# Causal attention inside a fused eight-layer program: two experts side by side on the array, and the four heads run as one stream

## The chip, the cores and the metric

One Trainium2 chip, one of its cores. The engines that matter here are TensorE (PE, matmuls; its weight loads are listed as PEld), VectorE (DVE), ScalarE (ACT) and GpSimd (POOL). The metric is the device time of one execution in microseconds (us), the median of several executions.

## What is computed

The program runs four graph layers and four expert layers on a `[4096, 128]` tensor. The change touches one of them, the second expert layer, which is a causal attention with 4 heads of width 32 over all 4096 positions. Each head has 4 query experts that share one key and one value projection:

```python
sx = einsum('bsh,ndh->bnsd', x, hl_w) + hl_b            # 4 heads of width 32
pad = sx == 0
q = einsum('bnsd,neod->bneso', sx, wq)                  # 4 experts per head
k = einsum('bnsd,nod->bnso', sx, wk)
v = einsum('bnsd,nod->bnso', sx, wv)
scores = einsum('bnesd,bntd->bnest', q, k) * d ** 0.5 + causal
att = softmax(scores, axis=-1)
qkv = where(pad, 0.0, einsum('bnest,bntd->bnesd', att, v))
gs = softmax(einsum('bnsf,nef->bnse', out, gate_w) + gate_b)   # out: the 4 experts side by side
mixed = einsum('bnsed,bnse->bnsd', out.reshape(b, nh, s, ne, d), gs)
hn = layernorm(mixed + sx, ln_g, ln_b)
```

After that come a small feed-forward network per head and a norm, in another stage that the change leaves alone.

## The kernel before

`second_expert_layer` fills constants (`attention_constants`), normalises and transposes `x` (`norm_stage`), and then runs `heads_stage`. The 4096 queries of a head are cut into 8 groups of 512 (index `sg`), each of 4 tiles of 128; the keys are cut in the same way. A unit is one expert and one query group. In the kernel before, a hardware loop runs over the 4 heads, and each turn of it has three parts, one after the other:

1. Projections. For each of the 8 groups: the head's slice `sx` (L1548), four queries and the key as fp16 splits (L1561), value and `sx` in natural layout (L1566). ACT takes the high halves out of PSUM (L1685), DVE subtracts for the low halves (L1781).
2. Attention, in an order that class `Schedule` writes out: expert by expert, and in each expert the 8 groups. The events are
   - M, one block of scores of 128 queries by up to 512 keys on PE (L1590, on the diagonal with a mask, L1594), of which DVE takes the row maximum (L1796);
   - T, which turns the negated maxima of a unit (split into three fp16 parts on POOL, L1733 to L1739) into rows on PE (L1601), so that they are three further rows of the query operand (copied by ACT, L1701);
   - E, scores transposed, 128 keys by 512 queries, for two key tiles (L1617, mask L1620), of which ACT takes the exponential (L1709);
   - A, the product with the values in fp32 (L1632), 64 columns wide. The even key tile goes to the lower and the odd one to the upper half of the array's columns. ACT copies the sums out (L1693);
   - O, a matmul with the constant `pick` that adds both halves and turns them back (L1642), after which DVE divides (L1807, L1811) and masks (L1814);
   - G and H, transposes and gate matmuls once a group's fourth expert is through.
   
   The maxima run ahead of E by a lead of 22 blocks that grows to 42; A runs 4 to 5 pairs behind E. M, T, O, G and H share a ring of three PSUM banks: PE may write a bank when its use three places earlier has been read.
3. The gate's softmax, the weighted mix, and the head's norm on DVE over all 32 tiles at once (`softmax_rows`, `norm_rows`).

In the text below a round is one E event with its A event: two score blocks, one exponential, two value products, and on average two M blocks. There are 288 rounds in a head and 1152 in all, before and after.

## Time and profile before

| | us |
|---|---|
| median of 3 runs (5557.07 to 5578.58) | 5566.79 |
| profiled execution, own time | 5579.0 |
| its span, first to last instruction | 5577.2 |
| `heads_stage` in that span | 1284 to 4032, 2748 |
| PE busy in the span | 4720.0 (85%) |
| DVE, ACT, POOL busy | 3733.0, 2625.5, 157.1 |

The profile records one execution. A matmul's end is modelled, so a long run of busy PE is not by itself PE at its peak; distances between starts tell more.

### The profile page before, as it was taken

How to read it: one execution, taken by the hardware profiler on the slowest of the kernel's cores; microseconds unless marked ns; L12 is line 12 of the kernel's file. 1: busy time of each engine (PE TensorE's matmuls, PEld its weight loads, DVE VectorE, ACT ScalarE, POOL GpSimd, SP SyncE). 2: the span in 40 equal slices, each digit the busy share in tenths (PEclk: the TensorE clock that was granted, in tenths of full speed). 3: DMA queues.
4: the chain of work that ended last, by engine and by line, in shares of the span. 5: the costliest groups of instructions: out<-in, count | busy, mean ns of one | idle time of the engine just before them, and what ended most of it. 6: DMA issues, size and time to landing. Idle time of an engine off the chain costs nothing. (4 is left out here: it accounts for less than half of the span.)

```text
span 5577.2 us, 86441 instructions
## 1 busy us (share of the span) xinstructions
PE 4720.0 (85%) x28912; PEld 2810.8 (50%) x28912; DVE 3733.0 (67%) x5746; ACT 2625.5 (47%) x3083; POOL 157.1 (3%) x550
## 2 busy tenths in 40 slices
PE   6686958887999979998899979999737886785999
PEld 2375748873333333333333333334326885475776
DVE  8886558877666476664766647666458995787444
ACT  1164446765555445554455545555315564464222
POOL 0000000000000000000000000000000000001000
PEclk9898979998999989999899988999858998897999
DMA  0192014420000000000000000000004430193000
GB/s 23 75 346 80 0 76 151 150 105 4 1 1 1 1 1 1 1 1 1 1 1 1 1 1 1 1 1 1 1 0 181 165 135 12 51 352 110 0 0 15
DMA packets 36124, 286.34 MB, mean 51 GB/s; under 512 B 5989, under 2 KB 16797, under 8 KB 19197
## 3 DMA queue, kind: packets, MB, share of 16 engines
q1 hardware_dynamic: 35837, 282.82, 13.7%
q8 instruction: 143, 2.34, 0.2%
q14 instruction: 144, 1.18, 0.1%
HBM read 280.71 MB, written 2.10 MB: 51 GB/s over the span
## 5 line engine op out<-in xcount | busy, mean ns | idle before, releaser
L1796 DVE TENSOR_REDUCE l1f_pm<-banks 128x1 f32<-128x512 f32 (+3 forms) x2304 | 1382.1, 642 | 736.3 <-PE banks L1590 571.2
L1709 ACT ACTIVATE l1f_PT<-banks 128x1024 f32<-128x1024 f32 (+4 forms) x1408 | 1075.5, 811 | 986.4 <-PE banks L1617 788.2
L1632 PE MATMUL banks<-l1f_PT,l1f_V 128*64 128x512 f32 (+3 forms) x4608 | 1082.1, 574 | 0.0
L1590 PE MATMUL banks<-l1f_kT,l1f_qT 96*128 96x512 f16 (+3 forms) x2304 | 784.2, 374 | 81.8 <-DVE x_normed L1811 63.4
L1617 PE MATMUL banks<-l1f_qT,l1f_kT 99*128 99x512 f16 (+3 forms) x2304 | 662.9, 365 | 0.0
L1632 PEld LDWEIGHTS banks<-l1f_PT,l1f_V 128*64 128x64 f32 x4608 | 315.3, 137 | 518.0 <-issue 414.6
L1590 PEld LDWEIGHTS banks<-l1f_kT,l1f_qT 96*128 96x128 f16 x2304 | 231.0, 102 | 588.7 <-DVE l1f_pm L1796 227.7
L1617 PEld LDWEIGHTS banks<-l1f_qT,l1f_kT 99*128 99x128 f16 x2304 | 211.1, 99 | 155.7 <-ACT l1f_PT L1709 15.0
L1180 PE MATMUL banks<-l1g_R,l1a_PT 128*128 128x129 f32 x2048 | 261.6, 282 | 31.8 <-ACT l1a_PT L1111 22.0
L1180 PE MATMUL banks<-l2g_R,l2a_PT 128*128 128x129 f32 x2048 | 256.3, 278 | 31.8 <-ACT l2a_PT L1111 28.5
L1180 PEld LDWEIGHTS banks<-l1g_R,l1a_PT 128*128 128x128 f32 x2048 | 244.5, 195 | 46.5 <-ACT l1a_PT L1111 29.8
L1180 PEld LDWEIGHTS banks<-l2g_R,l2a_PT 128*128 128x128 f32 x2048 | 239.3, 191 | 45.9 <-ACT l2a_PT L1111 40.0
L540 ACT ACTIVATE l3e_sil<-banks 128x512 f32<-128x512 f32 (+1 forms) x192 | 114.4, 596 | 292.8 <-PE banks L244 292.8
L553 DVE SCALAR_TENSOR_TENSOR l3e_hid<-banks,l3e_sil 128x512 f32<-128x512 f32 (+1 forms) x192 | 132.5, 690 | 123.1 <-ACT l3e_sil L540 123.1
L712 PE MATMUL banks<-l0a_Rs,l0a_high 128*128 128x258 f16 x1024 | 177.5, 275 | 42.7 <-DVE l0a_low L738 42.7
L712 PE MATMUL banks<-l3a_Rs,l3a_high 128*128 128x256 f16 x1024 | 176.6, 275 | 41.3 <-DVE l3a_low L738 41.3
L182 PE MATMUL banks<-ident,x_normed 128*128 128x128 f32 x256 | 48.6, 378 | 182.2 <-DVE x_normed L151 182.2
L1111 ACT ACTIVATE l1a_PT<-banks 128x1024 f32<-128x1024 f32 x128 | 128.1, 1020 | 133.4 <-PE banks L1165 133.4
L527 PEld LDWEIGHTS banks<-l3f_w,l3e_hid 128*128 128x128 f32 (+1 forms) x1536 | 180.3, 191 | 6.8
L1165 PE MATMUL banks<-ident,l1a_A 128*128 128x128 f32 x1024 | 138.4, 281 | 51.9 <-DVE l1a_A L1044 39.6
L244 PE MATMUL banks<-l3f_xs,l3f_w1s 128*128 (+1 forms) x576 | 157.0, 381 | 29.9 <-ACTq L534 29.9
L527 PE MATMUL banks<-l3f_w,l3e_hid 128*128 128x128 f32 (+1 forms) x1536 | 180.5, 274 | 0.0
(414 smaller groups left out, 7298.4 us busy)
## 6 DMA issues: line engine op xcount, KB each, us to landing
l0a_at<-adjT_dram SPq DMA_DIRECT2D x32, 2048.0 KB, 7.9
l1a_A<-adj_dram SPq DMA_DIRECT2D x32, 2048.0 KB, 7.8
l2a_A<-adj_dram SPq DMA_DIRECT2D x32, 2048.0 KB, 7.9
l3a_at<-adjT_dram SPq DMA_DIRECT2D x32, 2048.0 KB, 8.0
l3f_w<-L_ffn_w_dram SPq DMA_DIRECT2D x2, 1364.0 KB
out_dram<-x_nat SPq DMA_DIRECT2D x1, 2048.0 KB, 8.7
l2f_w<-L_ffn_expert_w_dram SPq DMA_DIRECT2D x3, 384.0 KB, 5.1
l0f_w<-L_ffn_W_dram SPq DMA_DIRECT2D x1, 1024.0 KB, 5.8
```

Source lines behind the costliest of these rows:

```text
L244: last = nc.tensor.matmul(out, a[:, ka, a_cols], b[:, kb, b_cols], start=(i == 0), stop=(i == 2))
L527: last = nc.tensor.matmul(core.psum[6 + ex % 2][:, r * P:(r + 1) * P], hid[0:m, ex % 2, c, r * P:(r + 1) * P], w2[0:m, ex, c, :], start=(c ...
L553: nc.vector.scalar_tensor_tensor(hid[0:m, s % 2, c, :], core.psum[C + c][0:m, :], 1.0 / WEIGHT_UNIT, sil[0:m, c, :], ALU.mult, ALU.mult).t ...
L712: last = nc.tensor.matmul(core.psum[q % 2][:, 0:2 * width], high[:, q % S, block_j], Rs[:, j, :, :].rearrange("p k w -> p (k w)"), start=( ...
L1111: nc.scalar.activation(PT[:, 2 * b:2 * b + 2, :], core.banks[:, 2 * (b % 2):2 * (b % 2) + 2, :], ACT.Exp if leaky else ACT.Copy).then_inc( ...
L1165: last = nc.tensor.transpose(bank[:, r % GT * P:(r % GT + 1) * P], turned_from[:, q if leaky else q % LB, j * P:(j + 1) * P], core.ident[: ...
L1180: last = nc.tensor.matmul(core.psum[4 + q % OB][:, 0:D + 1], PT[:, j // GT, j % GT * P:(j % GT + 1) * P], R[:, j, :], start=(j == 0), stop ...
L1590: last = nc.tensor.matmul(bank[:, 0:width], h.qT[0:STACK, e, (sg * GT + r) * P:(sg * GT + r + 1) * P], h.kT[0:STACK, c * GW:c * GW + width ...
L1617: last = nc.tensor.matmul(bank[:, lo:GW], h.kT[:, j * P:(j + 1) * P], h.qT[:, e, sg * GW + lo:(sg + 1) * GW], start=True, stop=not diag)
L1632: last = nc.tensor.matmul(core.psum[7][half:half + VW, lo:GW], h.V[:, j, :], h.PT[:, k % SLOTS, jj, lo:GW], start=(p == 0 and (sg > 0 or j ...
L1709: last = nc.scalar.activation(h.PT[:, k % SLOTS, jj, lo:GW], core.banks[:, b + jj.start:b + jj.stop, lo:GW], ACT.Exp, scale=ROOT)
L1796: nc.vector.tensor_reduce(h.pm[:, r, c:c + 1], ring_bank(x)[:, 0:width], AX.X, ALU.max).then_inc(s["m_read"], 1)
```

## The change

The work per block stays; its arrangement in `heads_stage` changes.

- The units are ordered by head, query group, expert. The hardware loop is gone, and all 4 heads stand in one list of events. E and A take one key tile of two experts, instead of two key tiles of one expert: expert `e` uses the lower column half, expert `e+1` the upper one, with the same keys and values.
- The projections become events X, Q and V of the same list, two steps ahead (a step is one head and query group; there are 32). They use the ring of three banks. The low halves are subtracted on POOL, from an fp32 copy that ACT makes beside the fp16 one.
- O is four transposes for two units, not eight matmul instructions for one (an fp32 matmul is two instructions in the trace, a transpose one).
- T loads 128 columns (zero but for three) instead of 3, and so writes all 128 PSUM partitions.
- Softmax's end, mix and norm become event Z on POOL, step by step: 26 instructions with powers in place of reciprocal and square root. DVE keeps the shift of the gate's softmax, ACT its exponential.
- The lead of the maxima grows to 84, the lag of T from 8 to 14 blocks. M blocks are held back until their step is projected.

```diff
-FIRST_LEAD, FULL_LEAD = 22, 42
-TURN_LAG = 8
+FIRST_LEAD, FULL_LEAD = 22, 84
+TURN_LAG = 14
...
-        self.pick = sb("pick", [2 * VW, HD + 1])
...
+        self.m3 = sb("m3", [P, QS, GT, P], FP16)
...
-        units = [(e, sg) for e in range(QS) for sg in range(G)]
+        self.units = [(n, sg, e) for n in range(HEADS) for sg in range(G) for e in range(QS)]
...
+        def projection(st):
+            return [("X", st)] + [("Q", st, e) for e in range(QS + 1)] + [("V", st)]
...
-            while m < min(upto, len(blocks)):
+            while m < min(upto, len(blocks)) and blocks[m][1] // QS < projected:
...
+        for w in range(len(self.units) // 2):
+            n, sg, e = self.units[2 * w]
+            if e == 0 and w // 2 + 2 < STEPS:
+                coming += [projection(w // 2 + 2)[0], None, None] + projection(w // 2 + 2)[1:]
+            for j in range(GT * (sg + 1)):
...
-                goal = 2 * k + min(FULL_LEAD, FIRST_LEAD + k // 2)
+                goal = 2 * k + min(FULL_LEAD, FIRST_LEAD + k)
                 maxima(goal - 1)
+                if coming:
+                    piece = coming.pop(0)
+                    if piece is not None:
+                        ev.append(piece)
+                        projected += piece[0] == "V"
...
+            self.late += [None, ("G", st), ("H", st), ("Z", st)]
...
-            with pe.Fori(0, HEADS) as n:
...
+                    for ee in range(2):
+                        last = nc.tensor.matmul(core.psum[7][ee * VW:(ee + 1) * VW, lo:GW], h.V[:, n % 2, j, :],
+                                                h.PT[:, k % SLOTS, ee, lo:GW], start=(j == 0),
+                                                stop=(j == GT * sg + GT - 1), skip_group_check=True)
...
+                    for r in range(GT):
+                        last = nc.tensor.transpose(bank[:, r * P:(r + 1) * P], h.oT[:, w % 2, r * P:(r + 1) * P],
+                                                   core.ident[:, :])
+                    last.then_inc(s["po_full"], 1)
...
+                    nc.scalar.activation(dst, ring_bank(x)[0:STACK, :], ACT.Copy, scale=1.0 / WEIGHT_UNIT)
+                    if sch.rank[x] >= 3:
+                        act.wait_ge(s["qk_split"], sch.rank[x] - 2)
+                    nc.scalar.activation(h.rest[lo:lo + HD, sch.rank[x] % 2, :], ring_bank(x)[lo:lo + HD, :], ACT.Copy,
+                                         scale=1.0 / WEIGHT_UNIT).then_inc(s["qk_high"], 1)
...
+                elif x[0] == "Q":
...
+                    nc.gpsimd.tensor_tensor(dst, h.rest[lo:lo + HD, sch.rank[x] % 2, :], dst, ALU.subtract)
+                    pool.drain().then_inc(s["qk_split"], 1)
...
+                    fold(sums, HD)
+                    nc.gpsimd.tensor_scalar(scale, sums[:, :, 0], 1.0 / HD, EPS_HEAD, ALU.mult, ALU.add)
+                    pool.drain()
+                    nc.gpsimd.tensor_tensor(scale, scale, h.minus[:, 1, :], ALU.pow)
...
+                    pool.drain().then_inc(s["z_done"], 1)
...
+                    dve.wait_ge(s["v_sums"], st + 1)
+                    if st >= XBUFS:
+                        dve.wait_ge(s["z_done"], st - XBUFS + 1)
```

Three places show the new order. The first is PE in the steady run of one head, round the event O. Before, the value products (L1632) of the last round of a unit are followed by O with `pick` (L1642, 33 columns out for each tile):

```order
L1590 MATMUL banks<-l1f_kT,l1f_qT 128x512
L1632 MATMUL banks<-l1f_PT,l1f_V 64x512 x4
L1581 REGISTER_ALU
L1642 MATMUL banks<-l1f_pick,l1f_oT 128x33 x4
L1581 REGISTER_ALU
L1590 MATMUL banks<-l1f_kT,l1f_qT 128x512
```

After the change the same place, in the first head, has the transposes (L1623), a query projection (L1555) and the new T (L1584) between the M blocks (L1573), the E blocks (L1598) and the value products (L1614):

```order
L1614 MATMUL banks<-l1f_PT,l1f_V 64x512 x4
L1623 MATMUL banks<-ident,l1f_oT 128x128 x4
L1573 MATMUL banks<-l1f_kT,l1f_qT 128x512
L1598 MATMUL banks<-l1f_qT,l1f_kT 128x512 x2
L1573 MATMUL banks<-l1f_kT,l1f_qT 128x512
L1555 MATMUL banks<-l1f_sxs,l1f_wqs 96x512
L1573 MATMUL banks<-l1f_kT,l1f_qT 128x256
L1576 MATMUL banks<-l1f_tri,l1f_unit 128x128
L1584 MATMUL banks<-ident,l1f_m 128x128 x4
L1598 MATMUL banks<-l1f_qT,l1f_kT 128x512 x2
```

The projections moved out of a phase of their own into the rounds, O has the form of a transpose, and T is as wide as the array.

The second place is PE in the first rounds of a new head (here the last one). The M blocks (L1573) stand still until the value projection (L1561) of the third group has gone by, and then come in a row, with T (L1584) between them and no E (L1598) or value product (L1614):

```order
L1614 MATMUL banks<-l1f_PT,l1f_V 64x256 x2
L1614 MATMUL banks<-l1f_PT,l1f_V 64x128 x2
L1598 MATMUL banks<-l1f_qT,l1f_kT 128x512 x2
L1561 MATMUL banks<-l1f_wvi,l1f_sx 128x64 x4
L1573 MATMUL banks<-l1f_kT,l1f_qT 128x512 x2
L1573 MATMUL banks<-l1f_kT,l1f_qT 128x128
L1576 MATMUL banks<-l1f_tri,l1f_unit 128x128
L1573 MATMUL banks<-l1f_kT,l1f_qT 128x512 x2
L1573 MATMUL banks<-l1f_kT,l1f_qT 128x256
L1576 MATMUL banks<-l1f_tri,l1f_unit 128x128
L1584 MATMUL banks<-ident,l1f_m 128x128 x4
```

In the whole list there are 26 rounds without an M block ahead of each of the three head borders, then 48 blocks in a row, and 9 rounds later 24 more. The last 42 rounds of the program have none either.

The third place is POOL at the end of event Z. Before, POOL has nothing but the four small instructions of T's split (L1733 to L1739) in these loops. Now the last instructions of Z (L1760 to L1768), that split (L1722 to L1728), and the subtractions of the next step's `sx` (L1709) and queries (L1716) stand in one queue:

```order
L1760 TENSOR_SCALAR l1f_scale<-l1f_sums 128x4
L1762 TENSOR_TENSOR l1f_scale<-l1f_scale,l1f_minus 128x4
L1764 TENSOR_TENSOR l1f_hn<-l1f_hn,l1f_scale 128x128
L1766 TENSOR_TENSOR l1f_hn<-l1f_hn,l1f_lng 128x128
L1768 TENSOR_TENSOR l1f_fx<-l1f_hn,l1f_lnb 128x4x32
L1722 TENSOR_TENSOR l1f_m<-l1f_nm,l1f_zero 128x4
L1724 TENSOR_TENSOR l1f_nd<-l1f_nm,l1f_m 128x4
L1726 TENSOR_TENSOR l1f_m<-l1f_nd,l1f_zero 128x4
L1728 TENSOR_TENSOR l1f_m<-l1f_nd,l1f_m 128x4
L1709 TENSOR_TENSOR l1f_sxs<-l1f_sx,l1f_sxs 32x512
L1716 TENSOR_TENSOR l1f_qT<-l1f_rest,l1f_qT 32x512 x3
```

What T and the projections need now stands behind the 26 instructions of Z.

## Rows read from the trace of the kernel before

**Rows 1.** The page, busy time of each engine.

```profile
PE 4720.0 (85%) x28912; PEld 2810.8 (50%) x28912; DVE 3733.0 (67%) x5746; ACT 2625.5 (47%) x3083; POOL 157.1 (3%) x550
```

**Rows 2.** Windows (start:end, length, busy us by engine, granted clock): first head; four heads' sum.

```profile
1284.00:1974.00 690.00, 629.79 (x3160) 258.70 (x3160) 430.21 (x816) 344.16 (x484) 25.88 (x128) 0.95 0.00 1
...
sum 2748.00, PE 2517.14 PEld 1036.42 DVE 1716.28 ACT 1376.13 POOL 103.53; mean PE 629.28 PEld 259.11 DVE 429.07 ACT 344.03 POOL 25.88
```

**Rows 3.** The same view, stretches of the first head; columns as above.

```profile
1284.00:1326.00 42.00, 35.31 (x125) 17.23 (x126) 36.35 (x75) 29.67 (x56) 0.00 (x0) 0.80 0.00 1
1326.00:1349.00 23.00, 21.01 (x89) 8.28 (x88) 19.44 (x39) 8.22 (x15) 2.43 (x12) 0.69 0.00 1
1498.30:1644.60 146.30, 141.96 (x737) 56.56 (x737) 93.04 (x176) 76.86 (x104) 6.47 (x32) 1.00 0.00 1
1644.60:1790.90 146.30, 141.96 (x738) 56.58 (x738) 93.02 (x176) 76.87 (x104) 6.46 (x32) 1.00 0.00 1
1790.90:1940.20 149.30, 142.37 (x727) 60.62 (x726) 65.70 (x130) 74.51 (x102) 3.24 (x16) 0.97 0.00 1
1940.20:1974.00 33.80, 3.52 (x20) 3.17 (x20) 22.71 (x34) 2.99 (x5) 0.00 (x0) 0.56 0.01 3
```

**Rows 4.** Timeline of PE, steady run: start us, duration us, engine, line.

```profile
1606.29 0.22 PE L1594 MATMUL banks<-l1f_tri,l1f_unit 128*128 128x128 f16 x1
1606.44 0.39 PE L1601 MATMUL banks<-ident,l1f_m 128*3 128x128 f16 x4
1606.76 0.60 PE L1617 MATMUL banks<-l1f_qT,l1f_kT 99*128 99x512 f16 x2
...
1607.51 1.94 PE L1632 MATMUL banks<-l1f_PT,l1f_V 128*64 128x512 f32 x8
1609.38 0.39 PE L1590 MATMUL banks<-l1f_kT,l1f_qT 96*128 96x512 f16 x1
```

**Rows 5.** Event O and the transposes: PE timeline, and one group of PE.

```profile
1710.93 1.08 PE L1642 MATMUL banks<-l1f_pick,l1f_oT 128*128 128x33 f32 x8
1711.84 0.38 PE L1590 MATMUL banks<-l1f_kT,l1f_qT 96*128 96x512 f16 x1
...
1943.12 0.63 PE L1650 MATMUL banks<-ident,x_normed 128*128 128x128 f32 x4 [1.15 <-DVEq L1816]
...
L1590 PE MATMUL banks<-l1f_kT,l1f_qT 96*128 96x512 f16 x1920 | 700.8, 391 | 70.3 <-DVE x_normed L1811 63.4 <-DVE l1f_pm L1796 4.0 <-ACT l1f_qT L1701 1.4
```

**Rows 6.** Timeline of PE in the projections.

```profile
1294.85 1.10 PE L1566 MATMUL banks<-l1f_wvi_n,l1f_sxT 32*128 32x64 f32 x8
...
1300.71 1.10 PE L1548 MATMUL banks<-x_normedT,l1f_hlw_n 128*96 128x512 f32 x2
```

**Rows 7.** Timeline of DVE: four row maxima back to back.

```profile
1700.60 2.40 DVE L1796 TENSOR_REDUCE l1f_pm<-banks 128x1 f32<-128x512 f32 x4 [1.02 <-PE banks L1590]
```

**Rows 8.** Groups of ACT in the heads: busy us, mean ns.

```profile
L1709 ACT ACTIVATE l1f_PT<-banks 128x1024 f32<-128x1024 f32 x896 | 889.3, 1023 | 800.8 <-PE banks L1617 788.2
...
L1685 ACT ACTIVATE l1f_qT<-banks 96x512 f16<-96x512 f32 x128 | 65.2, 573 | 0.9 <-PE banks L1561 0.4
```

**Rows 9.** ACT's copies that close the last two units: timeline.

```profile
1917.95 0.60 ACT L1693 ACTIVATE l1f_oT<-banks 128x512 f32<-128x512 f32 x1
...
1940.18 0.60 ACT L1693 ACTIVATE l1f_oT<-banks 128x512 f32<-128x512 f32 x1 [3.75 <-PE banks L1632]
```

**Rows 10.** POOL: groups by form, and the timeline of two small instructions.

```profile
L238 POOL TENSOR_TENSOR l0f_xs<-x_normedT,l0f_xs 128x4096 f16<-128x4096 f32 x1 | 7.9, 7935 | 291.4 <-ACT l0f_xs L231 291.4
...
L1405 POOL MEMSET l1f_kT<- 3x4096 f16 x1 | 3.5, 3507 | 0.1
L238 POOL TENSOR_TENSOR l2f_w1s<-l2f_w,l2f_w1s 128x768 f16<-128x768 f32 x1 | 1.8, 1751 | 0.0
...
1709.92 0.21 POOL L1733 TENSOR_TENSOR l1f_m<-l1f_nm,l1f_zero 128x4 f16<-128x4 f32 x1 [25.96 <-DVEq L1802]
1710.26 0.20 POOL L1735 TENSOR_TENSOR l1f_nd<-l1f_nm,l1f_m 128x4 f32<-128x4 f32 x1
```

More of the change, by code:

```diff
@@ L1439, in __init__ @@
-        blocks = [("M", u, r, c) for u, (e, sg) in enumerate(units) for r in range(GT) for c in range(sg + 1)]
+        self.units = [(n, sg, e) for n in range(HEADS) for sg in range(G) for e in range(QS)]
+        blocks = [("M", u, r, c) for u, (n, sg, e) in enumerate(self.units) for r in range(GT) for c in range(sg + 1)]
         ends = {}
-        for n, x in enumerate(blocks):
-            ends[x[1]] = n + 1
-        ev, waiting, k, m, turned = [], [], 0, 0, 0
-        self.gate = []
+        for i, x in enumerate(blocks):
+            ends[x[1]] = i + 1
@@ L1453, in maxima @@
                     ev.append(("T", turned))
                     turned += 1
+        for st in range(2):
+            ev.extend(projection(st))
+        projected = 2
+        coming = []
         maxima(FIRST_LEAD)
-        for u, (e, sg) in enumerate(units):
-            for p in range(2 * sg + 2):
-                if p == 0:
-                    maxima(ends[u])
-                    while turned <= u:
+        for w in range(len(self.units) // 2):
[3 more added lines that the diff above has]
+            for j in range(GT * (sg + 1)):
+                if j == 0:
+                    maxima(ends[2 * w + 1])
+                    while turned <= 2 * w + 1:
@@ L1469, in __init__ @@
                 if len(waiting) > DELAY + 1:
[L1470 removed]
+                    self._close(ev, waiting.pop(0), waiting.pop(0))
                 maxima(goal)
         while waiting:
[L1473 removed]
+            self._close(ev, waiting.pop(0), waiting.pop(0))
         if self.owed is not None:
[L1475 to L1477 removed]
@@ L1478, in __init__ @@
-        self.m_blocks = sum(1 for x in ev if x[0] == "M")
-        self.users = [x for x in ev if x[0] in "MTOGH"]
-        self.turn = {x: n for n, x in enumerate(self.users)}
+            self._turn_back(ev)
+        ev += [x for x in self.late if x is not None]
+        self.events = ev
+        self.users = [x for x in ev if x[0] in "MTOGHXQV"]
+        self.turn = {x: i for i, x in enumerate(self.users)}
         self.rank = {}
-        seen = dict.fromkeys("MTOGH", 0)
+        seen = dict.fromkeys("MTOGHXQV", 0)
@@ L1727, in _, with fold @@
         @block.gpsimd
         def _(pool):
-            with pool.Fori(0, HEADS) as n:
-                for u in range(NU):
-                    nm, m3 = h.nm[:, u % 2, :], h.m3[:, u % 2, :, :]
-                    pool.wait_ge(s["nm_ready"], n * NU + (u + 1))
+            def fold(t, width):
+                while width > 1:
+                    width //= 2
+                    nc.gpsimd.tensor_tensor(t[:, :, 0:width], t[:, :, 0:width], t[:, :, width:2 * width], ALU.add)
+                    pool.drain()
```

595 lines of the change are left out of this document (292 added, 303 removed).

## The prediction, made before the changed kernel ran

> **What bounds the kernel now.** The page says PE 85% busy, ahead of DVE with 67% [rows 1], but that is an average over eight layers. The busy time by window shows that the stage with the heads takes 2748 us, four times nearly the same 687 us [rows 2]. Within a head [rows 3] the reader should see four different things. The projections take 42 us at a granted clock of 0.80, with PE, DVE and ACT all busy 30 to 36 us, each waiting for the next. The first 23 us of attention are a start-up at 0.69: DVE takes 22 row maxima before the first exponential. Then come stretches of one expert each: two in a row last 146.3 us, at clock 1.00, with PE busy 142 us, DVE 93, ACT 77. Here PE is the bound. The last expert takes 149.3 us, with gate work and without the last 42 M blocks. At the end are 33.8 us in which PE does 3.5 us and DVE mixes and normalises.
>
> So two things could shorten the stage: less PE time in the expert stretch, of which there are 16, and the 42 + 23 + 34 us round it, 99 us in each head.
>
> **The change part by part.** I rebuild the stage as 16 expert stretches plus what is added, and compare with 2748 us.
>
> *Value products.* Eight products (two rounds) take 1.87 us from start to start [rows 4], 0.43 us for a pair of instructions in both column halves, two pairs a round. On the diagonal the halves had unequal lengths, 512 with 384 and 256 with 128 columns, so the longer one counted: 768 columns for a unit. With one key tile and two experts the halves are equal, and two units share 512 + 384 + 256 + 128: 640 for a unit. 128 columns in four passes at the full clock of 2.4 GHz are 0.21 us, for seven of eight groups. In group 0 both tiles went to the lower half, 1280 columns instead of 640: 1.07 us. Together 2.6 us for a stretch.
>
> *O.* Eight `pick` instructions took 0.91 us to the next M [rows 5]. M then waited for DVE to free the bank: 63.4 us for 128 units [rows 5], 0.5 us each. Together 1.41 us, eight times in a stretch: 11.3 us. A transpose of this size costs 0.11 us (four: 0.63 us, of which about 0.3 is one alone [rows 5]), so four cost 0.44 us. DVE now multiplies twice the width, and I let the wait grow to 0.65 us. That is 1.09 us four times, 4.4 us. Saved: 6.9 us.
>
> *T.* From the mask matmul to the next E with T between are 0.47 us [rows 4]. The mask's 128 columns and the four of T, at 0.055 us each, explain 0.28 us. The rest is two gaps of 0.1 us, as there is one ahead of the 64-column value products and one behind. T was 3 columns wide (128 by 3), and is now as wide as M and E. I take the gaps as gone: 0.2 us, 1.6 us for a stretch; if not, 26 us of the sum come back.
>
> The stretch then takes 146.3 - 2.6 - 6.9 - 1.6 = 135.2 us, a round 1.88 us; 16 stretches are 2163 us.
>
> *Gate.* Stretch 4 was 3.0 us longer while it had 42 M blocks less (about 0.22 us each, 9 us) [rows 3]: 12 us for 8 groups, 48 us in all.
>
> *Projections.* On PE a step costs two instructions of 0.43 us for X [rows 6], five query or key matmuls of 512 columns (0.22 us), and 0.9 to 1.1 us for V [rows 6]: 3.0 us, for 32 steps 96 us. The bound above is 35.3 us PE busy for 8 steps [rows 3], 4.4 us a step, 141 us. I take the lower one, since the clock is full in the rounds. The cover of the work on ACT, DVE and POOL is the round's PE time.
>
> *Start and end.* One start-up is left of four: two projected steps ahead of the first M, one after the other, about 14 us beyond PE's share, and 12 us of the 23 us in rows 3. At the end O, G, H and Z follow the last product, about 20 us. The constants grow too: `kT` alone is 3.5 us more (twice 3.5 [rows 10]), with V and `m3` 6 us. Together 52 us.
>
> *M blocks in a row.* They are the first new wait. At the three head borders PE issues 48 and then 24 M blocks without any E. DVE needs 0.60 us for a full block [rows 7] and less on the diagonal, about 41.5 us for the 72, of which 16 us (72 x 0.207 us, and six T) are in PE's sum already. What is left is 25 us, queued behind by every E and A: 76 us for three borders. Rounds without M cost 1.39 us (22.2 us for 16, [rows 9]), so PE is not lost there.
>
> *ACT.* A round with a query projection gives ACT 1.02 + 2 x 0.57 us [rows 8], 2.2 us with gaps against PE's 2.1, and against 1.6 where there is no M. That is 0.5 us in 26 steps and 3 us in the six steps next to borders: 31 us.
>
> *POOL.* Z is the second new wait, and the least known price. A subtraction of 4096 elements takes 7.94 us, one of 768 takes 1.75, one of 4 takes 0.2 [rows 10]: 0.2 us and 1.95 ns an element. Two small ones in a row start 0.34 us apart [rows 10], so 0.14 us goes into the drain. The 26 instructions of Z have 2068 elements: 4.0 + 26 x 0.34 = 12.8 us. For the two powers no row exists. I take them as other instructions of 4 elements; a few us each is the other end. While Z runs, T's split (1.35 us) and the projections' subtractions (0.2 + 1.0 + 0.14 = 1.34 us) wait in POOL's queue, and for them PE. In the order of events I counted rounds of 1.88 us from Z to where PE wants these results, with Z starting one round late. In the steps 1 and 5 of a head a unit's last M stands right behind Z, and T comes 7 rounds on: 1.9 + 12.8 + 1.35 - 13.1 = 3 us of waiting. Behind step 0 the next X comes 3 rounds on, and its Q at 6: another 1.34, so 6 us. Behind step 7 the next head's key split has 4 short rounds, some 8.8 us, with three subtractions to go: 10 us. That makes 22 us for a later head and 10 us for the first: 77 us. Elsewhere T has 13 or more rounds of cover, 24 us, which hides Z.
>
> The sum: 2163 + 48 + 96 + 52 + 76 + 31 + 77 = 2543 us, 205 us less than 2748. Against the profiled execution's own 5579 us that is 5374; the median of the runs is 12 us lower, so I predict 5567 - 205 = 5362 us, 3.7% less.
>
> **A rule that speaks against it.** Z moves plain elementwise work to POOL. The Trainium skill, "GPSIMD Engine Reference", section on performance versus the Vector engine, calls POOL the wrong place for it, about half as fast as VectorE, and gives 2.6 cycles of 1.2 GHz for an element; by that figure Z would take 13.3 us and the sum would be some 8 us longer. Its specifications add that POOL shares SBUF interfaces with DVE, when DVE reads two SBUF operands or is in a two-port mode; no row here has both at once, and DVE mostly reads PSUM in the rounds.
>
> **The rivals.**
> - *Z is slow on POOL.* Fifteen places wait for it (three in the first head, four in each other), so each us of Z beyond 12.8 costs 15 us. The gain of 205 us is gone when Z takes 12.8 + 205 / 15 = 26.5 us, that is, 1 us for each instruction; past 23 us the places with 13 rounds of cover join in. At 30 us it ends slower, near 5640. For it speaks that the powers have no row and that narrow, strided operands have none; against it, the even 0.34 us of the four split instructions.
> - *The expert stretch keeps its 146.3 us.* If something other than PE's own work sets its length, such as DVE's release of the three banks, only the phases round it go: 11.1 x 16 = 178 us of the sum come back, and 27 us are left: about 5540. For it: at O an M does wait for DVE [rows 5]. Against it: PE is busy 97% of the stretch and DVE 64% [rows 3].
> - *The new waits hide.* If PE's lead in A (4 to 5 rounds) and the lower cost of M-free rounds cover ACT's and half of POOL's and the borders' terms, about 105 us of 184 go: 5260.
>
> **How the numbers follow.** The forecast has 0.6, with a range of its own from 5290 to 5440: its lower end has the waits halved, its upper one Z at 16 us and V, T at their dear ends. The new waits hiding has 0.2, the unchanged stretch 0.08, the slow Z 0.12. The range that should hold the time in 8 of 10 cases reaches into the second and third: 5255 to 5490. A change of 0.5%, 28 us, is about what a measurement of this kernel can tell from none. Faster by more has 0.6 + 0.2 and part of the other two: 0.83. Within has 0.07, slower 0.10.
>
> **What would show it.** In the trace of after, a step of group 7 (64 rounds) in the middle of a head should take about 125 us, with PE at clock 1.00. O should be four transposes 0.11 us apart, T without gaps. At three places there should be some 30 us and then 15 us in which DVE alone is packed, ACT idle, PE below half busy and its clock lower. Z should be 26 POOL instructions in about 13 us, and PE's idle time should name POOL's splits. I am wrong if Z takes 20 us or more, if rounds with M stay near 2.03 us, or if other waits inside the rounds appear that I have not named.

## The result, and the profile after

The changed kernel takes 5481.5 us (5470.9 to 5486.3, four runs), the kernel before 5566.9 us (5557.1 to 5578.6): a ratio of 0.9836, 95% interval 0.9812 to 0.9859. That is 85 us less where 205 were forecast. The profiled execution of after took 5470.9 us and spans 5469.1 us, 108 us less than that of before. It is the shortest of its four, as that of before was a long one, so the trace shows some 23 us more gain than the medians. The layers behind the stage, which no edit touches, also differ from trace to trace, from 1533 to 1549 us at granted clocks of 0.900 to 0.887, so that a difference of some 15 us between two medians need not come from the stage.

The page of after, busy time of each engine, to be held against [rows 1]:

```profile
PE 4606.8 (84%) x28144; PEld 2678.5 (49%) x28144; DVE 3511.0 (64%) x5338; ACT 2659.9 (49%) x2941; POOL 721.1 (13%) x1577
```

The windows of after, in the columns of [rows 2]: the stage with the heads; the border from the first to the second head (the stretch with the first burst of M blocks, 20 us in the middle of it, 12 us behind it, and the next 20 us); groups 0 to 2 of the third head; and group 6 of the second and of the fourth head.

```profile
1284.00:3923.60 2639.60, 2412.86 (x11874) 909.43 (x11873) 1498.14 (x2831) 1410.76 (x1795) 661.62 (x1536) 0.94 0.00 1
...
1970.50:2008.00 37.50, 32.75 (x113) 10.59 (x113) 28.65 (x58) 7.94 (x13) 5.66 (x18) 0.59 0.00 0
...
1980.00:2000.00 20.00, 17.89 (x56) 5.23 (x55) 17.85 (x36) 1.77 (x3) 2.52 (x12) 0.50 0.00 0
2008.00:2020.00 12.00, 12.00 (x73) 5.96 (x72) 2.20 (x6) 10.06 (x17) 6.40 (x10) 1.00 0.01 2
2020.00:2040.00 20.00, 7.34 (x25) 2.18 (x23) 6.92 (x15) 2.69 (x4) 9.71 (x22) 0.59 0.00 0
...
2614.38:2782.88 168.50, 139.64 (x651) 55.63 (x650) 87.26 (x175) 71.70 (x106) 58.57 (x128) 0.79 0.00 1
...
2375.00:2490.49 115.49, 109.90 (x531) 39.56 (x530) 72.40 (x128) 63.49 (x76) 20.64 (x48) 0.99 0.00 1
3685.32:3793.78 108.46, 104.64 (x516) 37.57 (x515) 71.60 (x125) 56.58 (x64) 13.76 (x42) 1.00 0.00 1
```

The stage is 2640 us long instead of 2748; the forecast was 2543, so 97 us are missing. The last two lines point to the place. Both are 56 rounds of group 6 with the same attention work at nearly the same clock, and the first is 7.0 us longer. What differs is that the fourth head has no projection left to do for a later step: 12 instructions fewer on ACT (56.58 against 63.49 us busy), 15 fewer on PE.

At the border two things follow each other. In the burst PE and DVE are both nearly full, at a clock of 0.50. Behind it the clock is back at 1.00, until PE stands still for 12.6 us ahead of the 24 M blocks of the second burst, because POOL has not yet split the key of the next step:

```profile
2033.04 1.01 PE L1573 MATMUL banks<-l1f_kT,l1f_qT 96*128 96x512 f16 x2 [12.60 <-POOLq L1717]
```

The waits of PE in the stage (engine and line that waited, releaser: us in total, times, longest us):

```profile
PE banks L1573 <- POOLq L1717: 43.1, 6, 12.6
PE banks L1573 <- DVE l1f_at L1825: 28.2, 33, 1.5
PE banks L1573 <- DVE l1f_pm L1809: 24.1, 76, 0.8
PE banks L1555 <- ACT l1f_rest L1662: 21.3, 20, 1.4
PE banks L1555 <- DVE l1f_at L1825: 19.8, 20, 1.2
PE banks L1584 <- POOLq L1729: 19.6, 8, 2.6
PE banks L1555 <- POOLq L1710: 17.1, 5, 4.6
```

L1573 is M, L1555 Q, L1584 T. The three lines with POOL are 80 us, the forecast's term was 77. The two with `l1f_at` are O's bank: 48 us for 64 events, against 0.65 us each, 42 us. What the forecast had no line for is Q waiting for ACT's second copy of an earlier Q (`l1f_rest`) and for O.

The timeline of PE in a projection of the second head (start us, duration us, engine, line; in brackets idle time and releaser):

```profile
2284.85 0.60 PE L1598 MATMUL banks<-l1f_qT,l1f_kT 99*128 99x512 f16 x2
2285.29 0.38 PE L1573 MATMUL banks<-l1f_kT,l1f_qT 96*128 96x512 f16 x1
2285.58 0.42 PE L1555 MATMUL banks<-l1f_sxs,l1f_wqs 96*96 96x512 f16 x1
2285.84 0.38 PE L1573 MATMUL banks<-l1f_kT,l1f_qT 96*128 96x512 f16 x1
2286.05 0.60 PE L1598 MATMUL banks<-l1f_qT,l1f_kT 99*128 99x512 f16 x2
2286.49 0.38 PE L1573 MATMUL banks<-l1f_kT,l1f_qT 96*128 96x512 f16 x1
2288.20 0.42 PE L1555 MATMUL banks<-l1f_sxs,l1f_wqs 96*96 96x512 f16 x1 [1.33 <-ACT l1f_rest L1662]
2288.54 1.94 PE L1614 MATMUL banks<-l1f_PT,l1f_V 128*64 128x512 f32 x8
2290.41 0.66 PE L1623 MATMUL banks<-ident,l1f_oT 128*128 128x128 f32 x4
...
2293.22 0.42 PE L1555 MATMUL banks<-l1f_sxs,l1f_wqs 96*96 96x512 f16 x1 [1.23 <-DVE l1f_at L1825]
```

The reader should count users of the ring. Between the Q at 2285.58 and the one at 2288.20 stand two M blocks, so the second Q wants the bank of the first, three users back. Rounds come in pairs, and the round between the two Q had no value products to fill the time. ACT's timeline shows why the bank is still held:

```profile
2285.55 0.60 ACT L1683 ACTIVATE l1f_oT<-banks 128x512 f32<-128x512 f32 x1
2286.05 1.02 ACT L1676 ACTIVATE l1f_PT<-banks 128x1024 f32<-128x1024 f32 x1
2286.95 0.59 ACT L1659 ACTIVATE l1f_qT<-banks 96x512 f16<-96x512 f32 x1
2287.55 0.59 ACT L1662 ACTIVATE l1f_rest<-banks 32x512 f32<-32x512 f32 x1
2288.17 1.02 ACT L1676 ACTIVATE l1f_PT<-banks 128x1024 f32<-128x1024 f32 x1
```

The Q of 2285.58 is read from 2286.95 to 2288.14, behind a closing copy and an exponential. PE's next Q starts 0.06 us after that. Five microseconds on, a Q stands three users behind an O in the same way.

Z in POOL's timeline of after, first and last instructions and the two powers:

```profile
1391.77 1.05 POOL L1735 TENSOR_TENSOR l1f_mixed<-l1f_at,l1f_gs 128x512 f32<-128x512 f32 x1 [0.18 <-issue]
...
1393.84 1.03 POOL L1740 TENSOR_TENSOR l1f_scale<-l1f_gs,l1f_minus 128x4 f32<-128x4 f32 x1 [0.34 <-issue]
...
1403.12 1.02 POOL L1762 TENSOR_TENSOR l1f_scale<-l1f_scale,l1f_minus 128x4 f32<-128x4 f32 x1
...
1405.41 0.45 POOL L1768 TENSOR_TENSOR l1f_fx<-l1f_hn,l1f_lnb 128x128 f32<-128x128 f32 x1
```

From 1391.77 to 1405.86 are 14.1 us; 12.8 were forecast. A power of 4 elements is 1.02 us where another instruction of 4 is 0.20 [rows 10]. The two of them cost 1.6 us more than forecast, which is more than the whole difference of 1.3 us.

### The profile page after: what moved, and what is told of

Same layout as the page of the kernel before. It is cut to its first block and busy times, and to the rows that moved or that the text cites. A ratio compares the mean times of both kernels' runs of the same rounds, so it can differ in the third digit from the quotient of the medians.

```text
span 5469.1 us, 78388 instructions
## 1 busy us (share of the span) xinstructions
PE 4606.8 (84%) x28144; PEld 2678.5 (49%) x28144; DVE 3511.0 (64%) x5338; ACT 2659.9 (49%) x2941; POOL 721.1 (13%) x1577
## 3 DMA queue, kind: packets, MB, share of 16 engines
q8 instruction: 119, 1.95, 0.1%
## 5 line engine op out<-in xcount | busy, mean ns | idle before, releaser
L1676 ACT ACTIVATE l1f_PT<-banks 128x1024 f32<-128x1024 f32 (+3 forms) x1152 | 1064.2, 951 | 937.8 <-PE banks L1598 717.7
L1614 PE MATMUL banks<-l1f_PT,l1f_V 128*64 128x512 f32 (+3 forms) x4608 | 1052.4, 578 | 0.0
L1573 PE MATMUL banks<-l1f_kT,l1f_qT 96*128 96x512 f16 (+3 forms) x2304 | 814.9, 388 | 109.1 <-POOLq L1717 43.1
L1598 PE MATMUL banks<-l1f_qT,l1f_kT 99*128 99x512 f16 (+3 forms) x2304 | 663.4, 366 | 2.1 <-ACT l1f_qT L1667 1.8
L1573 PEld LDWEIGHTS banks<-l1f_kT,l1f_qT 96*128 96x128 f16 x2304 | 225.4, 100 | 684.7 <-DVE l1f_pm L1809 324.8
L1614 PEld LDWEIGHTS banks<-l1f_PT,l1f_V 128*64 128x64 f32 x4608 | 284.1, 138 | 505.1 <-issue 431.2
L1598 PEld LDWEIGHTS banks<-l1f_qT,l1f_kT 99*128 99x128 f16 x2304 | 213.1, 99 | 181.6 <-ACT l1f_PT L1676 36.2
```

Of the source, the lines that this page charges most:

```text
L1573: last = nc.tensor.matmul(bank[:, 0:width], h.qT[0:STACK, u // QS % QBUFS, e, r * P:(r + 1) * P], h.kT[0:STACK, n % 2, c * GW:c * GW + wid ...
L1598: last = nc.tensor.matmul(bank[:, lo:GW], h.kT[:, n % 2, j * P:(j + 1) * P], h.qT[:, w // 2 % QBUFS, e + ee, lo:GW], start=True, stop=not ...
L1614: last = nc.tensor.matmul(core.psum[7][ee * VW:(ee + 1) * VW, lo:GW], h.V[:, n % 2, j, :], h.PT[:, k % SLOTS, ee, lo:GW], start=(j == 0), ...
L1676: nc.scalar.activation(h.PT[:, k % SLOTS, :, lo:GW], core.banks[:, b:b + 2, lo:GW], ACT.Exp, scale=ROOT).then_inc(s["exped"], 1)
```

## The experiments

Times are compared with after's 5481.5 us; ratios are to the kernel before, in the same batch of runs. In the experiments "the stage" is counted in the one profiled execution of a kernel, from the first projection matmul to the last instruction of Z: 2633.8 us in after, 2746.4 us in the kernel before.

### The bank of a Q given back earlier

```diff
-nc.scalar.activation(dst, ring_bank(x)[0:STACK, :], ACT.Copy, scale=1.0 / WEIGHT_UNIT)
-nc.scalar.activation(h.rest[lo:lo + HD, ...], ring_bank(x)[lo:lo + HD, :], ACT.Copy, ...).then_inc(s["qk_high"], 1)
+rest = h.rest[0:STACK, sch.rank[x] % 2, :]
+nc.scalar.activation(rest, ring_bank(x)[0:STACK, :], ACT.Copy, scale=1.0 / WEIGHT_UNIT).then_inc(s["q_read"], 1)
+act.drain()
+nc.scalar.activation(dst, rest, ACT.Copy).then_inc(s["qk_high"], 1)
```

> After, but ACT first copies all 96 rows of a query or key projection in fp32 to SBUF and releases the ring bank there; the fp16 half is made from SBUF. ACT's work stays about equal (one copy of 96 rows more in fp32, one drain more). Theory ring (a Q costs 0.79 us in the rounds and not 0.22 because its bank of the three is held for two ACT copies of 0.57 us behind an exponential): the bank is free 0.57 us earlier 128 times, 30 to 60 us less than after, 5420 to 5450 us, and M's wait for l1f_rest (21 us) nearly gone. Theory PE (the rounds are PE's own work): within 10 us of after's 5482. Theory borders: the same, within 10 us.

5466.7 us, ratio 0.981 (0.9794 to 0.9827): 15 us less, but the interval overlaps that of after, and the stage is only 3 us shorter. Q's wait for `l1f_rest` fell from 21.3 to 11.1 us, its wait for O stayed at 19.8, and the three lines with POOL grew from 80 to 87 us. So the bank comes free earlier, and next to nothing of it is left in the stage.

### T three columns wide again

```diff
-last = nc.tensor.matmul(bank[:, r * P:(r + 1) * P], h.m3[:, u % QS, r, :],
+last = nc.tensor.matmul(bank[STACK:STACK + 3, r * P:(r + 1) * P], h.m3[:, u % QS, r, STACK:STACK + 3],
```

> After, but T is three columns wide again (the split's columns alone, rows 93 to 95 of the bank) as in the kernel before. By the prediction's term (a gap of 0.1 us on each side of a narrow T) 256 gaps come back: 20 to 26 us slower, about 5505 us. If the width of T sets nothing, as its 0.69 us between starts in after suggests: within 5 us of 5482, and T's distance to the next instruction unchanged. If the wide T costs more for its full-width weights, up to 10 us faster.

5478.7 us, ratio 0.9832 (0.9807 to 0.9857): no difference in the medians, while the stage is 13 us longer. From the first of T's four matmuls to the next E are 0.318 us in the median instead of 0.234 (56 places in each trace, from the distances of starts). So a narrow T does leave a gap of 0.08 us behind it. From the mask matmul ahead of T to T it is 0.16 us in both kernels. Whether the gap behind costs this kernel time is open between the two measures.

### The kernel before with a wide T

```diff
-self.m3 = sb("m3", [P, 2, GT, 3], FP16)
+self.m3 = sb("m3", [P, 2, GT, P], FP16)
...
-last = nc.tensor.matmul(bank[STACK:STACK + 3, r * P:(r + 1) * P],
+last = nc.tensor.matmul(bank[:, r * P:(r + 1) * P],
```

> The kernel before with one part of the change alone: T's operand is 128 columns wide, zero but for the three, so that T is as wide as M and E. By the prediction's term (two gaps of 0.1 us around a narrow T, 128 units) it is 20 to 26 us faster than before: about 5543 us. After with a narrow T was 3 us from after, inside its scatter; by that the width sets nothing here either: within 8 us of 5567.

5558.0 us against 5566.1, ratio 0.9985 (0.9973 to 0.9997, ten runs): 8 us less, a third of the term; the stage is 13 us shorter. The timeline of PE, to be held against [rows 4]:

```profile
1599.64 0.22 PE L1595 MATMUL banks<-l1f_tri,l1f_unit 128*128 128x128 f16 x1
1599.70 0.38 PE L1602 MATMUL banks<-ident,l1f_m 128*128 128x128 f16 x4
1599.92 0.60 PE L1618 MATMUL banks<-l1f_qT,l1f_kT 99*128 99x512 f16 x2
```

From the mask to the next E are 0.28 us where [rows 4] has 0.47 (medians of 36 places without a wait: 0.280 and 0.467). Here both gaps go, as the prediction read them. They are 24 us in 128 units, and a third to a half of that reaches the time.

### Projections three steps ahead

```diff
-QBUFS, XBUFS = 3, 4
+QBUFS, XBUFS = 4, 5
...
-        for st in range(2):
+        for st in range(3):
             ev.extend(projection(st))
-        projected = 2
+        projected = 3
...
-            if e == 0 and w // 2 + 2 < STEPS:
+            if e == 0 and w // 2 + 3 < STEPS:
```

(The line below it asks for step `w // 2 + 3` in the same way.)

> After, but the projections run three steps ahead of the exponentials instead of two (one more buffer of qT and of sx, three steps in a row at the start), so that at a head border M blocks can flow on and the bursts of 48 and 24 M blocks disappear. Theory borders (bursts, and the half clock they leave behind): 60 to 80 us less than after, 5400 to 5420; the start grows by one step's projections, 5 to 8 us. Theory ring: the bursts were priced rightly at 76 us, but DVE still has to find room for the same maxima in the rounds; 30 to 50 us less. If M only moves into rounds that have no room on PE: within 15 us of 5482.

5422.2 us, ratio 0.9737 (0.9717 to 0.9757): 59 us less; the stage is 42 us shorter. The first E starts 11.4 us later, for the third projected step, so the heads behind it gave back 53 us by the stage and 70 by the medians. Groups 0 to 2 of the third head, in the columns of the windows above:

```profile
2621.44:2762.25 140.81, 113.36 (x591) 49.19 (x590) 67.49 (x138) 70.83 (x103) 57.35 (x120) 0.89 0.00 1
```

140.8 us instead of 168.5 at a granted clock of 0.89 instead of 0.79; part of it returns in group 7, where M no longer pauses (in the second head 131.7 us from its first exponential to that of the next group, instead of 124.0). This does not price the bursts by themselves: M's wait for POOL's key split, 43.1 us in after, is gone from the rows as well, and the forecast had that under POOL.

### Z's arithmetic left out

```diff
 pool.wait_ge(s["gs_exp"], st + 1)
-nc.gpsimd.tensor_tensor(mixed..., h.at..., over(g..., HD), ALU.mult)
-...
-nc.gpsimd.tensor_tensor(hn, hn, rows(h.lng[:, :], GT), ALU.mult)
-pool.drain()
+hn = h.sx[:, st % XBUFS, :, :]
 nc.gpsimd.tensor_tensor(h.fx[:, tiles(st), ...], hn, rows(h.lnb[:, :], GT), ALU.add)
```

> After without the arithmetic of Z: POOL adds lnb to sx and writes it, one instruction in place of 26, so the gating, the mixing and the normalisation of the heads are left out. By the prediction's term (77 us of waits for POOL; the trace of after names 80 us) it is 60 to 80 us faster, plus some 13 us at the end of the stage: 5390 to 5420 us. If PE's waits for POOL only cover waits for ACT or DVE that come next: 20 to 40 us faster. If Z also slows DVE over the port that POOL shares, more than 100 us.

5386.1 us, ratio 0.9668 (0.965 to 0.9685): 95 us less; the stage is 89 us shorter. Some 13 of them lie at the end of the stage, so POOL's waits are worth 75 to 82 us, as the forecast had it. DVE's row maxima, with Z and without, as groups of DVE in after and in this run (busy us, mean ns):

```profile
L1809 DVE TENSOR_REDUCE l1f_pm<-banks 128x1 f32<-128x512 f32 x1920 | 1243.9, 686 | 647.1 <-PE banks L1573 475.2 <-PE banks L1576 152.8 <-issue 0.4
```

```profile
L1775 DVE TENSOR_REDUCE l1f_pm<-banks 128x1 f32<-128x512 f32 x1920 | 1243.1, 686 | 629.5 <-PE banks L1573 462.3 <-PE banks L1576 148.0 <-issue 0.4
```

686 ns in both: Z does not slow DVE's maxima, which read PSUM.

### Z in pieces

POOL's code for Z becomes a generator that pauses behind each instruction that is drained, and `XBUFS` goes from 4 to 5:

```diff
 elif x[0] == "Z":
-    ...                                  # 26 instructions in a row
+    queue.append(gated(x[1]))
+elif x[0] == "E":
+    for _ in range(3):
+        while queue and next(queue[0], queue) is queue:
+            queue.pop(0)
```

> After, but the 26 instructions of Z go into POOL's queue three to a round instead of all at once, so that the splits of T and of the projections stand behind 1.6 us of Z and not 14 us; one more buffer of sx, since Z ends later. Theory POOL order (80 us of PE's idle time named POOL, and leaving Z out gave 96 us): 45 to 70 us less than after, 5412 to 5437 us. If POOL's sum of work were the cost, or its port: within 10 us of 5482.

5425.9 us, ratio 0.9742 (0.9718 to 0.9765): 56 us less, and a stage 35 us shorter, with the same work on POOL. So a good part of what Z cost was the order in POOL's queue.

### Pieces of a projection in every second round

```diff
-coming += [projection(w // 2 + 2)[0], None, None] + projection(w // 2 + 2)[1:]
+coming += projection(w // 2 + 2)
...
-if coming:
+if coming and k % 2 == 0:
```

> After, but the pieces of a projection go out in every second round, the one in which value products follow, instead of one a round. Theory ring, in the form that the trace of after now suggests: rounds come in pairs, a short one of 0.87 us and a long one of 2.85 us, each round with two M blocks; a Q stands exactly three users behind the Q or O of the round before, so it wants that very bank, which ACT or DVE has not left yet (a Q waited 1.49 us for the Q before, another 1.39 us for O). With two rounds between, the waits of Q for l1f_rest (21 us) and for l1f_at (20 us) go: 30 to 45 us less than after, 5437 to 5452 us. Theory PE (a Q costs what it costs on PE): within 10 us of 5482. Theory borders: projections end some 5 rounds later before the bursts, 10 us slower or the same.

5480.9 us, ratio 0.9842 (0.9826 to 0.9859): nothing; the stage is 6 us longer. But two opposite things happened. The windows of this run, group 6 of the second head and groups 0 to 2 of the third:

```profile
2384.40:2496.05 111.65, 108.50 (x532) 39.26 (x531) 72.28 (x128) 63.19 (x76) 20.73 (x48) 1.00 0.00 1
2616.94:2791.81 174.87, 142.88 (x652) 54.60 (x651) 86.64 (x175) 70.46 (x106) 58.77 (x128) 0.77 0.00 1
```

Group 6 is 3.8 us shorter than in after (115.49) with the same work, the border 6.4 us longer (168.50). And the waits of PE in the stage:

```profile
PE banks L1573 <- POOLq L1717: 70.4, 7, 11.3
PE banks L1573 <- DVE l1f_at L1825: 47.9, 52, 1.5
...
PE banks L1555 <- DVE l1f_pm L1809: 10.0, 36, 0.7
```

Q's waits for `l1f_rest` and for O are gone from the top, but O's 20 us moved to M (28.2 to 47.9, so O's bank was now late for an M), and the wait of the bursts' first M for POOL's key split grew from 43.1 to 70.4 us, since the projections end later there.

### The low halves left out, and taken by DVE

Left out:

```diff
-nc.scalar.activation(dst, ring_bank(x)[0:STACK, :], ACT.Copy, scale=1.0 / WEIGHT_UNIT)
-nc.scalar.activation(h.rest[lo:lo + HD, ...], ring_bank(x)[lo:lo + HD, :], ACT.Copy, ...).then_inc(s["qk_high"], 1)
+nc.scalar.activation(dst, ring_bank(x)[0:STACK, :], ACT.Copy, scale=1.0 / WEIGHT_UNIT).then_inc(s["qk_high"], 1)
...
-nc.gpsimd.tensor_tensor(dst, h.rest[lo:lo + HD, sch.rank[x] % 2, :], dst, ALU.subtract)
```

> After without the low halves of queries and keys: ACT copies each Q once (0.57 us instead of 1.14), POOL subtracts nothing for it, so that q and k are rounded to fp16 and the output is not the reference's. In after a step of group 6 takes 115.5 us with a projection in it and 108.5 in the last head, where none is left: 7 us, forecast 3.0 + 0.4. Theory ring and ACT (a Q's bank is held while ACT works off an exponential and two copies): the step falls by 2 to 2.5 us, 60 us less than after and some 10 us more of POOL's waits, 5410 to 5430 us. Only the holding time of the bank: 15 us less, as copying to SBUF first gave. PE's own work: within 10 us of 5482.

5421.9 us, ratio 0.9734 (0.9713 to 0.9755): 60 us less, the expected number, and a stage 49 us shorter, but not where it was expected. Windows of group 6 of the second head and of groups 0 to 2 of the third:

```profile
2350.70:2465.33 114.63, 109.88 (x531) 39.58 (x530) 72.38 (x128) 60.45 (x71) 14.91 (x43) 0.99 0.00 1
2586.20:2747.85 161.65, 139.49 (x651) 54.79 (x650) 86.15 (x175) 62.47 (x91) 41.57 (x113) 0.80 0.00 1
```

The step in the rounds lost 0.9 us, not 2 to 2.5; the border lost 6.9, as POOL's key split came sooner (43.1 us of that wait became 20.2). Q's wait for O was untouched at 19.8 us. So ACT's second copy is one of several things that a Q waits for, and removing it alone leaves the next one.

Taken by DVE out of the bank, as the kernel before did:

```diff
+elif x[0] == "Q":
+    dve.wait_ge(s["qk_high"], sch.rank[x])
+    nc.vector.scalar_tensor_tensor(dst, ring_bank(x)[lo:lo + HD, :], 1.0 / WEIGHT_UNIT, dst,
+                                   ALU.mult, ALU.subtract).then_inc(s["qk_split"], 1)
```

> After, but the low halves of queries and keys are subtracted by DVE out of the bank, as in the kernel before: ACT's second copy (0.57 us, 160 times) and POOL's subtraction (1.15 us) go, DVE gets one instruction of 32 x 512 for each Q. Theory ring and ACT: ACT is relieved, but the bank is held until DVE, in its own order behind a maximum of 0.6 us, has read it: 20 to 45 us less than after, 5437 to 5462, of which some 10 from POOL. If DVE is the one that is late: 0 to 10 us slower, with Q's waits named for DVE.

5494.6 us, ratio 0.9865 (0.9843 to 0.9887): 13 us more; the stage is 24 us longer. In PE's waits the releaser changed its name:

```profile
PE banks L1573 <- DVE l1f_V L1796: 25.6, 8, 6.9
PE banks L1555 <- DVE l1f_qT L1803: 25.0, 32, 0.9
```

POOL's gain (the line of 43.1 us is no longer among the first) is eaten by DVE, which stands in its own order behind maxima.

### Three steps ahead and Z in pieces, with and without spacing

Both edits above in one kernel, once with the pieces of a projection in every second round (`XBUFS` 5) and once without (`XBUFS` 6).

> After with three edits at once: projections three steps ahead (alone 60 us less), their pieces in every second round, and Z in pieces. If borders, ring and POOL are separate losses, their gains add: 60 + 35 + 55, about 5330 us. If they cover each other (a wait for POOL in a border hides a wait for ACT), 5365 to 5385 us. Below 5362 the first prediction's time is reached with this order of events.

5323.6 us, ratio 0.9556 (0.9539 to 0.9573): 158 us less, the fastest version with all of the work; the stage is 140 us shorter.

> After with projections three steps ahead and Z in pieces, but one piece of a projection in every round, as in after (and a sixth buffer of sx). Tells what the spacing is worth once the borders are out of the way: with it the same kernel took 5324. If a step's projection costs 6.5 us without spacing and 4.4 with it, 30 steps give some 60 us: 5375 to 5390. If gains add plainly, 5482 - 60 - 56: 5366. If spacing is worth nothing: 5324 within 8.

5357.7 us, ratio 0.9618 (0.9598 to 0.9639): 124 us less, where 59 and 56 add to 115; the stage is 119 us shorter, where 42 and 35 add to 77. So neither edit takes the other's gain; in the stage part of what one frees hides behind what the other would free. Once the borders no longer wait for the last piece, spacing is worth 21 us of the stage (34 by the medians; in the two traces the layers behind the stage differ by 16). It is also shown by the same 56 rounds of group 6 (windows; without spacing, then with):

```profile
2250.69:2349.40 98.71, 94.04 (x468) 34.83 (x467) 62.33 (x111) 55.69 (x68) 19.84 (x44) 1.00 0.00 1
...
2349.40:2462.42 113.02, 109.83 (x532) 39.59 (x531) 72.28 (x128) 63.48 (x76) 20.66 (x48) 0.98 0.00 1
```

```profile
2344.34:2454.76 110.42, 108.42 (x532) 39.23 (x531) 72.18 (x128) 63.16 (x76) 20.66 (x48) 1.00 0.00 1
```

(The first line is group 5, for the comparison below.)

With the bank given back early as well:

> The fastest so far (projections three steps ahead, pieces in every second round, Z in pieces: 5324 us) with Q's bank released after ACT's first copy. PE waits there 3 us in all for Q's bank, so theory ring expects nothing more: 5316 to 5326. If ACT's later fp16 copy delays the key split, up to 10 us slower.

5338.1 us, ratio 0.9584 (0.9564 to 0.9605): 14 us slower; the stage is 10 us longer. Where Q no longer waits for its bank, giving it back early gains nothing. That the drain and the later fp16 copy are the cost is likely and was not tried.

### Half of the projections left out

What a projection costs in all, at the same place: in the kernels with three steps ahead and Z in pieces, without and with spacing, those of the third and fourth head are not issued.

```diff
-                        ev.append(piece)
+                        if piece[1] < 2 * G:
+                            ev.append(piece)
```

(The waits for them count only to the last one issued.)

> The kernel with projections three steps ahead and Z in pieces (5358 us), with the projections of the third and fourth head left out: these heads use what the second left in the buffers, and the output is not the reference's. Everything else keeps its order. By the forecast's price, 3.0 us of PE and 0.4 of ACT a step, 16 steps are 54 us: 5303. By the 6 to 7 us by which steps with a projection were longer in the trace of after, 96 to 112 us: 5246 to 5262, and the projections are the miss. In between, part of the miss is elsewhere.

5247.5 us, ratio 0.9431 (0.9414 to 0.9448): 110 us less than with all projections, 6.9 us for each of 16. The windows from the first exponential to the end of Z, with all projections and with half of them, differ by 100.5 us, 6.3 us for each:

```profile
1342.16:3808.67 2466.51, 2310.81 (x11774) 883.57 (x11772) 1482.88 (x2781) 1389.39 (x1754) 638.88 (x1502) 0.98 0.00 1
```

```profile
1337.21:3703.19 2365.98, 2239.27 (x11534) 853.24 (x11532) 1467.85 (x2733) 1279.60 (x1562) 527.93 (x1406) 0.99 0.00 1
```

Groups 5 and 6 of the second head, whose rounds now hold no projection, and the whole third head:

```profile
2245.34:2337.69 92.35, 90.05 (x453) 33.08 (x452) 61.35 (x108) 48.83 (x56) 12.95 (x38) 1.00 0.00 1
...
2337.69:2443.67 105.98, 104.56 (x517) 37.52 (x516) 71.46 (x125) 56.57 (x64) 13.76 (x42) 1.00 0.00 1
...
2570.90:3136.10 565.20, 545.26 (x2849) 208.05 (x2848) 367.22 (x681) 297.84 (x352) 110.30 (x336) 0.99 0.00 1
```

Groups 5 and 6 take 6.4 and 7.0 us less than 98.71 and 113.02. And the forecast for these rounds, 1.88 us each and 1.5 us of gate, gives 48 x 1.88 + 1.5 = 91.7 and 56 x 1.88 + 1.5 = 106.8: there it was right within 1%. The whole head by the same sum is 288 x 1.88 + 12 = 553 us and takes 565. The 12 us more lie at its ends: groups 0, 1 and 7 take 12.0, 41.4 and 126.2 us, by the sum 16.5, 31.6 and 121.8.

> The same left out of the kernel that also spaces the pieces (5324 us). By the 4.4 us that a step with a projection costs there, 70 us: 5254, about where the unspaced one ends, since in the heads without projections nothing is left to space; the difference that stays is that of the first two heads, some 17 us of 34. By the forecast's 3.4 us: 5270.

5257.4 us, ratio 0.9445 (0.9427 to 0.9463): 66 us less than with all projections, 4.1 us each, and a stage 74 us shorter, 4.6 us each. In the fourth head of both, seven of eight steps agree within 0.02 us, and one of 16 rounds takes 42.6 us in the unspaced and 46.7 in the spaced kernel. So without projections nothing is left to space. The spaced one ends 10 us behind, and not 17 ahead. In the traces its stage is 5 us longer, chiefly through that step and the like step of the third head, and the layers behind it are 6 us longer. Why those two steps differ is open.

## Why the prediction was wrong

**The term that failed: projections.** The prediction put a step at "3.0 us" of PE and at "0.5 us in 26 steps" of ACT (3 us in six more), and counted no wait of a Q for its bank, by the words "cover of the work on ACT, DVE and POOL is the round's PE time". Measured by leaving them out, in the kernel with three steps ahead and Z in pieces, a step is 6.3 us by the stage and 6.9 by the medians. Taken over to the 30 steps of after that lie in rounds, this is 189 to 207 us, where the forecast had 30 x 3.0 + 31 = 121. So 68 to 86 of the 97 us that the stage misses are here. The mechanism (projections spread over rounds) was right; the size of this term was not, and its wait was not foreseen. In group 6 the 7.0 us divide, by the distances between starts in after, into 3.65 of PE's own work (X 0.86, five Q 1.76, V 1.03; a Q among M blocks adds 0.33 to 0.35 us, not 0.22) and a remainder of 3.4 of waits. Of these 2.2 stand ahead of two Q, which want the bank of the Q or O of the round before; the rest lies ahead of T and between value products. The upper bound that the prediction had for PE, 4.4 us a step, is about what remains with spacing (4.1 to 4.6). It was set aside because the clock is full in the rounds, but group 6 takes its 7.0 us more at a clock of 0.99. The sentence among its conditions of failure, "if other waits inside the rounds appear that I have not named", is what happened.

**T.** The gaps were taken as gone, 26 us. In the kernel before they were read rightly: a wide T closes both, and 8 to 13 us come of it. In after only the gap behind T is closed; ahead of it 0.16 us stand between mask and T, and not 0.06. Why is open. So half of the term at most came.

**Rounds, O, gate.** Groups 5 and 6 without projections are right within 1%. A whole head without projections is 12 us longer than the sum, at its ends; whether that belongs to the rounds or to what is left of a border is not shown. O's wait is 0.75 us for each, 0.65 was assumed.

**POOL.** 77 us were forecast; 80 stand in the rows, and leaving Z out gave 75 to 82. (By the prediction's own prices the three places of the first head are 3 + 3 + 6 = 12 us and not 10, a difference without effect.) Z was 14.1 us for 12.8, through the two powers, for which no row had existed. The Trainium skill, "GPSIMD Engine Reference", section on performance versus the Vector engine, gives 2.6 cycles an element, by which, as an estimate with the 0.34 us an instruction of [rows 10], Z would take 13.3 us. That the trace is closer to this than to the forecast is chance: the 128 x 512 product of Z took 1.05 us, 1.66 ns an element beyond 0.20 us, less than the forecast's 1.95. The 2.6 cycles of 1.2 GHz in the Trainium skill, "GPSIMD Engine Reference", are 2.2 ns as an estimate, with which this instruction does not agree. The Trainium skill, "GPSIMD Engine Reference", section on specifications, has POOL contend with DVE when DVE reads two SBUF operands or is in a two-port mode. The maxima read PSUM, and 686 ns a maximum with Z and without cannot test that.

**Borders and end.** 76 us were forecast for the bursts at the borders. Three steps ahead gave 53 us by the stage and 70 by the medians, but with it went the 43 us in which M waited for POOL's key split. A comparison with that wait small on both sides: from the first exponential to the last, the four heads take 2496.8 us with Z's arithmetic left out and 2441.7 with Z in pieces and three steps ahead. The 55 us between them, less some 6 for the step that moved to the start, put the three bursts at about 50 us. This is an estimate. The end from the last closing copy (3901.8) to 3923.6 is 21.8 us for 20.

**The signs.** A step of group 7 was to take about 125 us, and in the second head it takes 124.0. That is luck. The 125 are 64 rounds at 1.88 us with gate and projection, but 26 of these rounds had no M block, which by the prediction's own 1.39 us makes them 13 us cheaper; the dearer projection and waits that it did not have filled the difference.

**The rivals.** Z slow: no. The stretch keeps its length: no, without a projection its rounds are 1.88 us in groups 5 and 6. New waits hide: no; POOL's came in nearly full, the borders' in good part. The time that came, 5482, lay near the upper end of the range for a reason that none of the rivals named, so that the range held it is luck.

What stays open is the division of the 3.4 us: removing ACT's second copy, giving the bank back early, and spacing each took only part, and O's wait passes from Q to the M that then stands third behind it. The other 11 to 29 of the 97 us are not assigned to a term: T and the ends of the heads went over, the bursts under, and the runs do not tell how these add up.

## What to carry to other kernels

When pieces of other work are laid into a loop whose buffers are a short ring, count the users between two of them: a piece that stands a whole turn behind a slow one waits for its release, and that price is not in the instruction's duration. Lay such pieces where the loop already has long work between them, and look whether their end, not their cost, decides something later. When long serial work goes into an engine's queue, interleave it with the short results that others wait for: the same 26 instructions in threes made the stage 35 us shorter (56 by the medians). And when a change touches one stage, compare that stage in the traces too: here the layers behind it moved by up to 16 us by themselves.

## What the runs showed of the hardware

- A power on POOL took 1.02 us for 4 elements a partition, other instructions of that size 0.20; 128 x 128 in fp32 took 0.40 to 0.45 us and 128 x 512 1.05.
- A Q, 512 columns into 96 rows of the bank, adds 0.33 us to the distance between two M blocks (0.29 to its own start, 0.25 from there), where a further M adds 0.22. Between E or mask blocks and an E, 15 places at the borders, the same Q adds 0.22. So the change of width alone is not what costs; what does was not tried.
- A T of 3 columns in the kernel before left 0.09 us ahead of it and 0.10 behind it that a T of 128 columns does not (mask to next E 0.467 and 0.280 us). In after the same comparison shows 0.08 us behind T and nothing ahead of it.
- In the middle of the first burst at the border to the second head PE was busy 17.89 and DVE 17.85 of 20 us, at a granted clock of 0.50, the lower of the two levels (1.2 and 2.4 GHz). In the 12 us behind the burst, with PE busy throughout, it was 1.00, and in the next 20 us, in which PE waited 12.6 us for POOL, 0.59. So the second loss of clock at this border followed the wait for POOL, not the first burst.
